# Eight-core transformer chain: LayerNorm rows turned by a product with a diagonal of inverse deviations, modulation on VectorE, weight copies on ScalarE, and top-16 sums inverted on VectorE

### Which function is being tuned?

```python
def modulated(x, l, k):              # k: 0 self, 1 cross, 2 MLP
    return layernorm(x) * (1 + scale[l][k]) + shift[l][k]    # per channel, from the condition

for l in range(3):
    x = x + gate[l][0] * (self_attention(modulated(x, l, 0)) @ w_so)    # 16 heads of 8; l=1 in shifted windows
    x = x + gate[l][1] * (cross_attention(modulated(x, l, 1)) @ w_co)   # 77 keys; l=1 keeps the top 16 scores
    x = x + gate[l][2] * mlp(modulated(x, l, 2))                        # gelu, gated silu, gelu (tanh)
nx = layernorm(x) * gamma + beta
evidence = softmax(nx @ Wq @ (ctx @ Wk).T * 128 ** -0.5) @ (ctx @ Wv)
# three experts with a router, a sigmoid gate, and x added
```

### What does the change do?

- In phases 1 to 9 ScalarE copies the centred rows from PSUM (`XN`) without waiting for `rstd`. GpSimd multiplies the identity (in phase 3 the shifted identity) by `rstd` into the diagonal `RD`, and TensorE multiplies `XN` transposed by `RD`, where before it transposed the scaled rows.
- `HT` is made by VectorE in all phases.
- The copies of the weights `m2`, `out` and `values` go from VectorE to ScalarE, after `XN`. VectorE's other copies come after `HT`, but for those in `keep_first`. The load of the Exp table in phase 3 comes before the copies of weights, and in phase 6 after them.
- The top-16 sums are inverted by VectorE's reciprocal, between its copies `copy_pt(p, 2)` and `copy_last_pt(p, 1)`; GpSimd still spreads them.
- The last phase's x is taken from `XN`, and the copy `XC` is gone.

```diff
--- before
+++ after
             pool.memset(VW[:, :, :, :, :], 0.0).then_inc(ready["consts"], 1)
-            pool.memset(minus_one[:, :], -1.0)
             pool.wait_ge(ready["consts"], 5)
             pool.memset(CX[:, X_MEAN:X_MEAN + 1], 1.0 / P).then_inc(ready["consts"], 1)
+
+            def over_deviation(p):
+
+                src = to_window if PHASES[p] == WINDOW else ident
+                if PHASES[p] == WINDOW:
+                    pool.wait_ge(ready["ident2"], 1)
+                pool.wait_ge(rstd_done.sem, rstd_done.count(p))
+                pool.tensor_scalar(RD[:, :], src, rstd[:, 0:1], None, ALU.mult).then_inc(rd_ready.sem, 1)
 
             def norm(p):
                 pool.wait_ge(var_ready.sem, var_ready.count(p))
                 pool.tensor_tensor(rstd[:, :], var_eps[:, :], minus_half[:, :], ALU.pow).then_inc(rstd_done.sem, 1)
+                if p:
+                    over_deviation(p)
 
             def centring():
                 pool.wait_ge(loaded["first"], 16)
...
                 add_halves(p, top_halved, 4 * pair + 3, sums[:, :, c0:c0 + 2].rearrange("p j c -> p c j").unsqueeze(3), half, 2)
 
             def over_top(p):
-                pool.wait_ge(top_halved.sem, top_halved.count(p, 8))
-                pool.tensor_tensor(over_sums[:, :, :].rearrange("p j c -> p (j c)"),
-                                   sums[:, :, :].rearrange("p j c -> p (j c)"),
-                                   minus_one[:, :].broadcast_to([P, H]), ALU.pow).then_inc(over_ready.sem, 1)
                 pool.wait_ge(over_ready.sem, over_ready.count(p))
                 dst, src = over_columns()
                 pool.tensor_copy(dst, src).then_inc(over_wide_ready.sem, 1)
...
                     gates(2)
                 if kind == ROPE:
                     rope_sum_q(p)
-            pool.wait_ge(ready["x_copied"], 1)
-            pool.tensor_scalar(XS[:, :], XC[:, 0:P], XC[:, X_MEAN - X_AT:], None, ALU.add).then_inc(ready["x_saved"], 1)
+            pool.wait_ge(xn_ready.sem, xn_ready.count(PROTO_AT))
+            pool.tensor_scalar(XS[:, :], XN[:, 0:P], XN[:, X_MEAN - X_AT:], None, ALU.add).then_inc(ready["x_saved"], 1)
 
         @block.scalar
         def _(act):
...
@@ -572,23 +576,36 @@
                 act.wait_ge(x_done.sem, x_done.count(p - 1))
                 act.activation(square[:, :], bank(BX, lo, lo + 1 + P), ACT.Square, scale=float(P) ** -0.5,
                                accum_out=var_eps[:, :]).then_inc(var_ready.sem, 1)
-                act.wait_ge(rstd_done.sem, rstd_done.count(p))
-                if p == PROTO_AT:
-                    act.wait_ge(ready["x_copied"], 1)
-                act.activation(XN[:, :], bank(BX, X_AT, X_AT + P), ACT.Copy, scale=rstd[:, 0:1]).then_inc(xn_ready.sem, 1)
-
-            def modulate(p):
-                l = LAYER[p]
-                if p != 1:
-                    act.wait_ge(kept["ada0_kept" if p == 0 else f"cols{l}_kept"], 1)
-                act.wait_ge(xnT_done.sem, xnT_done.count(p))
-                src = bank(BXT, XT_AT, XT_AT + P)
+                act.activation(XN[:, :], bank(BX, X_AT, NX), ACT.Copy).then_inc(xn_ready.sem, 1)
+
+            def keep_m2(l, a, b):
+                act.wait_ge(made[f"m2_{l}_made"], 1)
+                for j, src in ((0, a), (2, b)):
+                    act.activation(WM[l][:, j:j + 2, :], bank(src, 0, 2 * NY).rearrange("p (j d) -> p j d", d=NY),
+                                   ACT.Copy).then_inc(kept[f"m2_{l}_kept"], 1)
+
+            def keep_out(l, src, at):
+                act.wait_ge(made[f"out{l}_made"], 1)
+                act.activation(WO[l, "so"][:, :], bank(src, at, at + NY), ACT.Copy)
+                act.activation(WO[l, "co"][:, :], bank(src, at + NY, at + 2 * NY), ACT.Copy).then_inc(
+                    kept[f"out{l}_kept"], 1)
+
+            def keep_weights(p):
                 if p == 1:
-                    act.activation(HT[:, :], src, ACT.Copy).then_inc(h_ready.sem, 1)
-                    return
-                at = 2 * (p - 3 * l)
-                act.activation(HT[:, :], src, ACT.Identity, bias=AG[:, l, at:at + 1],
-                               scale=AG[:, l, at + 1:at + 2]).then_inc(h_ready.sem, 1)
+                    keep_m2(0, BQ, BSET)
+                if p == 3:
+                    keep_out(1, 0, 0)
+                if p == 4:
+                    keep_m2(1, 2, 3)
+                if p == 5:
+                    act.wait_ge(made["proto_w_made"], 1)
+                    keep_out(2, BQ, 96)
+                if p == 6:
+                    act.wait_ge(made["values_made"], 1)
+                    act.activation(VWH[0:NC, 3:, :], bank(BSET, 0, 4 * P, NC).rearrange("p (j d) -> p j d", d=P),
+                                   ACT.Copy).then_inc(kept["values_kept"], 1)
+                if p == 7:
+                    keep_m2(2, BQ, BSET)
 
             def copy_q(p):
                 l = LAYER[p]
...
@@ -746,9 +763,10 @@
             for p, kind in enumerate(PHASES):
                 if p and kind in NORMED:
                     norm(p)
-                if kind in HEADS + MLPS:
-                    modulate(p)
-                if kind in (WINDOW, ROPE):
+                if kind == WINDOW:
+                    preload(ACT.Exp, p)
+                keep_weights(p)
+                if kind == ROPE:
                     preload(ACT.Exp, p)
                 if kind in (SELF, CROSS, TOP):
                     copy_q(p)
...
                         ins = column(w(3, "hidden", (3 * j + 2) * P), cond, BQ, j * WIDE)
                     ins.then_inc(made["hidden3_made"], 1)
 
-            def transpose_xn(p):
+            def turn_xn(p):
+
+                out = bank(BXT, XT_AT, XT_AT + P)
                 pe.wait_ge(xn_ready.sem, xn_ready.count(p))
-                src = to_window if PHASES[p] == WINDOW else ident
-                if PHASES[p] == WINDOW:
-                    pe.wait_ge(ready["ident2"], 1)
-                pe.transpose(bank(BXT, XT_AT, XT_AT + P), XN[:, :], src).then_inc(xnT_done.sem, 1)
+                if p == 0:
+                    pe.transpose(out, XN[:, 0:P], ident).then_inc(xnT_done.sem, 1)
+                    return
+                pe.wait_ge(rd_ready.sem, rd_ready.count(p))
+                pe.matmul(out, XN[:, 0:P], RD[:, :], start=True, stop=True).then_inc(xnT_done.sem, 1)
 
             def project(p):
                 kind, l = PHASES[p], LAYER[p]
...
@@ -916,6 +937,8 @@
                 if kind == ROPE:
                     ins = pe.matmul(bank(BQ, P, 2 * P), rope_w[:, 0:P], HT[:, :], start=True, stop=True)
                 ins.then_inc(q_proj.sem, 1)
+                if kind == ROPE:
+                    pe.wait_ge(kept["values_kept"], 1)
                 if kind == WINDOW:
                     wv = w(l, "qkv", 2 * P).rearrange("p (i t d) -> p t i d", t=2, d=HD)
                     for t in range(2):
...
@@ -1067,7 +1090,6 @@
                     pe.wait_ge(kept["m2_0_kept" if p == 1 else "m2_2_kept"], 2)
                 if PHASES[p] == ROPE:
                     idle(1, 0)
-                    pe.wait_ge(kept["values_kept"], 1)
                 project(p)
                 if PHASES[p] == ROPE:
                     open_masked(p)
...
@@ -1375,42 +1397,42 @@
                 dve.tensor_copy(VC[l][0:NC, :, 1:, 0:HD], bank(src, P, 2 * P, NC).rearrange(
                     "p (c j d) -> p c j d", c=NCH, d=HD)).then_inc(kept[f"kv{l}_kept"], 1)
 
-            def keep_m2(l, a, b):
-                dve.wait_ge(made[f"m2_{l}_made"], 1)
-                for j, src in ((0, a), (2, b)):
-                    dve.tensor_copy(WM[l][:, j:j + 2, :], bank(src, 0, 2 * NY).rearrange(
-                        "p (j d) -> p j d", d=NY)).then_inc(kept[f"m2_{l}_kept"], 1)
-
-            def keep_out(l, src, at):
-                dve.wait_ge(made[f"out{l}_made"], 1)
-                dve.tensor_copy(WO[l, "so"][:, :], bank(src, at, at + NY))
-                dve.tensor_copy(WO[l, "co"][:, :], bank(src, at + NY, at + 2 * NY)).then_inc(kept[f"out{l}_kept"], 1)
-
-            def keep_weights(p):
+            def modulate(p):
+                l, src = LAYER[p], bank(BXT, XT_AT, XT_AT + P)
+                if p == 1:
+                    dve.wait_ge(xnT_done.sem, xnT_done.count(p))
+                    dve.tensor_copy(HT[:, :], src).then_inc(h_ready.sem, 1)
+                    return
+                if PHASES[p] == PROTO:
+                    scale, shift = vcol(3, "gamma"), vcol(3, "beta")
+                else:
+                    dve.wait_ge(kept["ada0_kept" if p == 0 else "cols0_kept" if p == 2 else f"cols{l}_kept"], 1)
+                    at = 2 * (p - 3 * l)
+                    scale, shift = AG[:, l, at + 1:at + 2], AG[:, l, at:at + 1]
+                dve.wait_ge(xnT_done.sem, xnT_done.count(p))
+                dve.tensor_scalar(HT[:, :], src, scale, shift, ALU.mult, ALU.add).then_inc(h_ready.sem, 1)
+
+            def keep_first(p):
+
                 if p == 1:
```

(55 more changed lines are left out.)

### Where does the old version spend its time?

One profiled execution on the slowest core, in us unless ns is written; L12 is line 12 of the kernel. 1 busy time (PEld: TensorE's weight loads), 2 busy tenths in 40 slices (PEclk: granted clock), 3 DMA queues, 4 the chain that ended last, 5 costly groups with the idle time before them and its releaser, 6 DMA issues.

```text
span 115.8 us, 2373 instructions; the slowest of 8 cores (114.1 to 115.8 us)
## 1 busy us (share of the span) xinstructions
PE 101.6 (88%) x887; PEld 74.7 (65%) x895; DVE 55.9 (48%) x246; ACT 58.7 (51%) x175; POOL 26.0 (22%) x63
## 2 busy tenths in 40 slices
PE   6979999899898899999792799979899899997980
PEld 2548887679775376497451477746775586786880
DVE  6426845632324863499994104434842173003372
ACT  5523703495448732367593022574633287457760
POOL 6700201000530321008969610011001000104000
PEclk9999999999999999999999656999999999999999
DMA  3799999991000000000000000000000000000000
GB/s 101 163 307 322 318 306 352 338 329 79 0 0 3 6 0 0 0 0 0 6 6 0 0 0 0 0 0 6 0 0 0 0 6 0 0 0 8 0 0 23
DMA packets 1884, 7.75 MB, mean 67 GB/s; under 512 B 464, under 2 KB 1232, under 8 KB 1488
## 3 DMA queue, kind: packets, MB, share of 16 engines
q1 hardware_dynamic: 1728, 7.53, 20.6%
q10 hardware_dynamic: 144, 0.07, 0.2%
HBM read 7.53 MB, written 0.07 MB: 66 GB/s over the span
## 4 chain that ended last, share of the span: by engine, by line
PE 57%; issue 13%; ACT 11%; POOL 9%; DVE 7%; ACTq 0%; POOLq 0%; DVEq 0%
PE PS L806 8%; PE PS L810 7%; PE PS L982 4%; PE PS L1012 3%; POOL rstd L441 3%; PE PS L1233 3%; PE PS L961 3%; PE PS L823 3%; POOL over_sums L521 3%; ACT HT L590 2%; PE PS L1021 2%; ACT E L660 2%; DVE MX L1464 2%; PE PS L900 2%; PE PS L991 2%
## 5 line engine op out<-in xcount | busy, mean ns | idle before, releaser
L806 PE MATMUL PS<-zero_b 128*128 128x512 bf16 x60 | 19.3, 430 | 1.5 <-POOL zero_b L429 0.9
L441 POOL TENSOR_TENSOR rstd<-var_eps,minus_half 128x1 f32<-128x1 f32 x10 | 5.5, 553 | 54.4 <-ACT square L573 54.3
L1464 DVE TENSOR_REDUCE MX<-PS 128x4 f32<-128x512 f32 (+2 forms) x20 | 9.8, 544 | 6.3 <-PE PS L961 5.7
L806 PEld LDWEIGHTS PS<-zero_b 128*128 128x128 bf16 x68 | 7.4, 115 | 6.3 <-issue 3.3
L568 ACT ACT_TABLE_LOAD x8 | 10.3, 1283 | 0.1
L633 ACT ACTIVATE E<-PS,MX 128x128 f32<-128x128 f32 (+2 forms) x24 | 6.0, 341 | 7.5 <-DVE MX L1464 7.5
L982 PE MATMUL PS<-FIRST,MX 128*128 128x128 f32 (+1 forms) x48 | 7.1, 278 | 0.6 <-DVE MX L1464 0.5
L590 ACT ACTIVATE HT<-PS,AG 128x128 f32<-128x128 f32 x8 | 3.7, 457 | 7.0 <-PE PS L900 7.0
L573 ACT ACTIVATE square<-PS 128x129 f32<-128x129 f32 x9 | 2.5, 280 | 8.1 <-PE PS L810 8.1
L991 PE MATMUL PS<-FIRST,E 128*77 128x128 f32 (+1 forms) x34 | 5.6, 280 | 1.0 <-POOL E L484 0.6
L578 ACT ACTIVATE XN<-PS,rstd 128x128 f32<-128x128 f32 x9 | 3.3, 367 | 6.0 <-POOL rstd L441 6.0
(11 more groups left out here) (291 smaller groups left out, 234.6 us busy)
## 6 DMA issues: line engine op xcount, KB each, us to landing
W<-in_w SPq DMA_DIRECT2D x1, 2052.5 KB, 22.4
W<-in_w SPq DMA_DIRECT2D x1, 1920.0 KB, 13.1
W<-in_w SPq DMA_DIRECT2D x1, 1600.0 KB, 17.0
W<-in_w SPq DMA_DIRECT2D x1, 768.0 KB, 7.4
W<-in_w SPq DMA_DIRECT2D x1, 320.0 KB, 5.7
W<-in_w SPq DMA_DIRECT2D x1, 192.0 KB, 4.5
W<-in_w SPq DMA_DIRECT2D x1, 128.0 KB, 2.3
TABLES<-in_tables SPq DMA_DIRECT2D x1, 128.0 KB, 13.0
```

The lines of the kernel that those rows point to most:

```text
L441: pool.tensor_tensor(rstd[:, :], var_eps[:, :], minus_half[:, :], ALU.pow).then_inc(rstd_done.sem, 1)
L806: pe.matmul(bank(at, 0, 512), zero_b[:, :].broadcast_to([P, P]), zero_b[:, :].broadcast_to([P, 512]), start=True, stop=True)
L1464: dve.tensor_reduce(MX[:, c, :], bank(c, 0, CH * n).rearrange("p (h k) -> p h k", h=CH), AX.X, ALU.max, negate=True).then_inc(max_done.sem, 1)
```

### What were the times without the change?

| what | before |
|---|---|
| measured time | 117.47 us (117.42 to 117.53) |
| profiled execution: its time, its span | 117.55 us, 115.8 us |
| cores' spans | 114.1 to 115.8 us |
| TensorE busy, weight loads | 101.6 us (88%), 74.7 us (65%) |
| VectorE, ScalarE, GpSimd busy | 55.9 us (48%), 58.7 us (51%), 26.0 us (22%) |
| chain that ended last | PE 57%, issue 13%, ACT 11%, POOL 9%, DVE 7% |
| mean granted clock of the shown core | 0.970 |

### What was predicted before the run?

The kernel was taken as one dependent chain, where LayerNorm or top-16 tail changes count nearly in full unless TensorE has other work. 117.5 - 2.2 - 2.2 + 2.8 = 115.9; forecast 116.1 us, range 115.0 to 117.6.

### What happened to the run time?

Run time stayed within half a per cent, up by 0.31%.

The kernel after takes 117.94 us (median of 9 runs, 117.59 to 118.06), against 117.50 us for the kernel before in the same 9 rounds: a ratio of 1.0031, with a 95% interval of 1.0016 to 1.0045. It is slower by 0.3%, where 116.1 us and faster were forecast. The profiled execution took 117.98 us, with spans of 114.9 to 116.2 us.

The account below looks back on a forecast made before the run.

Parts of the forecast that it names:

- The gain from the inverted sums: Top-16 tail: a shorter wait for the inverted sums, 2.2 us less, and a full TensorE clock behind it, 2.2 us less.
- the shorter wait: Top-16 tail: with VectorE's reciprocal the transpose of the inverted sums starts near 62.3 instead of 64.49 us, 2.2 us less.
- the clock: After the top-16 tail: with a 0.8 us TensorE pause the granted clock stays at 1.00, 2.2 us less through phase 5.
- the LayerNorm's loss: LayerNorms except phase 5's: GpSimd's multiply and the two-pass product outweigh the scaling that leaves the path, 2.8 us more together.
- The slack in phase 3: Phase 3's LayerNorm: TensorE comes late anyway, so only 0.15 us is lost there.
- The moved copies: Weight copies moved to ScalarE: they cost nothing, as ScalarE waits at those places.
- The way to the other side: Clock still lowered by the shorter pause or elsewhere by longer LayerNorm waits; nine dearer LayerNorms win, 118.1 us; slower 0.16.

### Why was the prediction wrong?

The main cause of the outcome is the LayerNorm's new form. Where ScalarE multiplied the centred rows by the inverse deviation `rstd` and TensorE transposed them, GpSimd now makes a diagonal of `rstd`, and TensorE multiplies the unscaled rows by it in two passes. This cost 4.2%, or 4.9 us: with the scaling on ScalarE and the transpose put back, and everything else of the change kept, the kernel takes 113.20 us (0.9611 of the kernel before in the same rounds), where the kernel after takes 117.94 us (1.0031). That is more than the inverted top sums give back; alone on the kernel before they bring 113.16 us (0.961), 3.9% or 4.6 us.

**The gain from the inverted sums was there, in both parts.** The forecast was 2.2 us from the shorter wait, and the stretch up to the turned sums fell by 2.29 us. It was another 2.2 us from the clock, with phase 5's dearer LayerNorm counted in, and from the turned sums to phase 5's first product with `HT` the time fell by 1.85 us (6.67 to 4.82). The forecast took the end of that stretch from the chain, 0.2 us too late. The clock's price alone was shown by filling TensorE's pause of 2.98 us with products of zeros, with GpSimd's power of 2.93 us still in place: 115.32 us, a ratio of 0.9793, or 2.4 us. Behind the pause of 2.98 us the granted clock is 0.50, which is 1.2 GHz; it stays at 1.00 behind a pause of 0.67 us (the kernel after) and behind the filled one, with 0.36 us left open. That it would stay was said to be seen after pauses of 0.8 us in the trace of the kernel before; the longest there, once TensorE runs, is 0.64 us. The Trainium skill, "TensorE: Matmul & The Clock Gate", Part 1, states that an idle TensorE falls to 1.2 GHz, and the traces agree in the level and in that idleness brings it about.

**The step that failed is the size of the LayerNorm's loss.** It was put at 0.33 us in phases 4, 6 and 7, 0.3 in phase 8, 0.38 in phases 1 and 9, 0.15 in phase 3 and 0.65 in phase 2, 2.8 us in all; it measured 0.44 to 0.71 us in these eight LayerNorms, 4.33 us. Phase 7 went from 2.48 to 3.00 us, and its terms were:

| from, to | before | after | change |
|---|---|---|---|
| `rstd` | 0.56 | 0.58 | +0.02 |
| end of `rstd` to the end of the scaled rows or the diagonal | 0.41 | 0.71 | +0.30 |
| to TensorE | 0.04 | 0.14 | +0.10 |
| start of the transpose or product to the start of `HT` | 0.43 | 0.57 | +0.14 |
| start of `HT` to the product that reads it | 0.60 | 0.56 | -0.04 |

- The operations were priced nearly right: 0.6 us for the multiply on GpSimd (0.610 measured), 0.12 us for the second pass (0.14), 0.05 us gained by `HT` on VectorE (0.04). With the 0.38 us that ScalarE's multiply took they add up to 0.29 us, and 0.33 was used, so 0.04 us at most was there for hand-overs.
- The hand-overs cost four times that. GpSimd's own wait between `rstd` and the diagonal is 0.09 us where ScalarE followed after 0.03, and TensorE starts 0.14 us after the diagonal where it started 0.04 us after the scaled rows. Together they are 0.16 us, most of what phase 7 lost beyond the forecast, and the same within 0.02 us in every other LayerNorm but phase 3's.
- The slack in phase 3 was small. It was thought that TensorE came late to the transpose anyway, so that 0.15 us would be lost and not 0.33. It did start 0.19 us after the scaled rows, where 0.04 is usual, but `HT` followed 0.37 us after that start and not 0.43, so `HT` was only 0.09 us late. And GpSimd took up its own result there after 0.16 us, not 0.09. The phase lost 0.50 us.
- Phase 1 lost 0.55 us and phase 9 the same, where 0.38 was forecast.

With 2.29, 1.85 and 4.33 us for its three terms the forecast's sum comes to 117.7 us.

**How the loss divides.** With the diagonal made by VectorE instead of GpSimd the kernel took 114.49 us, 2.9% or 3.4 us less than after: in phase 7 the time from the start of `rstd` to the product is 1.02 us there and 1.42 us with GpSimd. With the product replaced by a transpose of unscaled rows, behind the same wait for the diagonal, it took 116.43 us, 1.3% or 1.6 us less. The two add up to 5.0 us against the 4.9 of both together. The Trainium skill, "GPSIMD Engine Reference", section 4.1, advises VectorE for elementwise work on a tile, and the runs agree. It also calls GpSimd's one-input work "roughly line-rate"; here the one-input multiply by a value per partition took 0.610 us on GpSimd and 0.286 us on VectorE (median), so for this operation the measurement decides against that.

**The moved copies cost nothing, as forecast.** The kernel with all the change but the LayerNorm's form (113.20 us) equals the one with the inverted sums alone (113.16 us). Between these two, phase 2's LayerNorm is 0.15 us longer, as VectorE now makes the per-channel scales and shifts of layer 1 (`cols1`) after `HT` and TensorE waits for them. Against that, `HT` on VectorE brings 0.13 us in phase 6 and 0.02 to 0.04 in phases 3, 5, 7 and 8.

**The way to the other side was named wrongly.** It was to be a clock that stays low or falls elsewhere, at 118.1 us. The clock rose as forecast, and the loss outweighed the gain all the same; that 118.1 lies close to the 117.94 measured is luck. The range ended at 117.6 us because the loss of nine LayerNorms stood on one sum of 0.33 us, in which each missed 0.1 us counts ninefold.

What stays open: why TensorE starts 0.14 us after the diagonal whichever engine made it. It isn't the two-pass product, as the transpose put in its place starts 0.14 us after the diagonal too. In these kernels TensorE waits for two events, the rows and the diagonal. With the diagonal and its wait both gone it started 0.04 us after the rows, but no run took the second wait away alone.

### What carries over to other kernels?

Replacing an operation on a serial chain pays only if the new chain, hand-overs included, is shorter: here a 0.38 us multiply on ScalarE gave way to 0.62 us on GpSimd, a second pass of 0.14 us and 0.16 us more of hand-overs, nine times. When a change has two independent parts, time each alone: this one hid a gain of 3.9% under a loss of 4.2%. A pause of TensorE just ahead of dense work can be worth more than its length: here 2.3 us less of waiting brought 4.6 us. Filling it with products of zeros gives the clock's share back (2.4 us here) even where the awaited work can't be sped up.

### What did the runs show of the hardware?

- Sixteen columns raised to a power took GpSimd 2.93 us, one column 0.55 to 0.57 us; a reciprocal of the sixteen took VectorE 0.24 us.
- GpSimd copied 128x128 float32 values in 0.29 us, and multiplied them by a value per partition in 0.61 us.
- In the profiled execution of the kernel before all eight cores have the pause of 2.98 or 2.99 us and then a stretch at a granted clock of 0.50. On seven of them it begins within the pause and lasts 6.8 us; on core 1 it begins 1.3 us after the pause, with the transpose behind the pause still at 1.00, and lasts 3.4 us. Filled for 2.78 us, with 0.36 us left open, the pause was followed by 1.00. In one other execution of the kernel before, one core had a mean granted clock of 1.00, and its span was 112.8 us, where the other seven had 114.1 to 115.7.
- A wait of GpSimd for its own result showed 0.09 us in the chain (0.16 in phase 3); ScalarE or VectorE picked the same result up after 0.02 to 0.03 us in phase 7.
